# Softmax sums of the odd column: reciprocal, store and load each moved earlier in their engine's order

**Profile.** The page is one execution under the profiler, slowest core; times in us unless marked ns, Lnnn a source line. Parts: engine busy times, 40 slices in busy tenths (PEclk is TensorE's granted clock), DMA queues, the critical chain, the costliest instruction groups (busy, mean ns, idle before and its releaser), DMA issues.

```text
span 4039.0 us, 106083 instructions
## 1 busy us (share of the span) xinstructions
PE 3781.5 (94%) x37116; PEld 3231.9 (80%) x37116; DVE 3129.1 (77%) x6294; ACT 1850.6 (46%) x2332; POOL 3229.0 (80%) x2352
## 2 busy tenths in 40 slices
PE   1189999999999999999999999999999999999997
PEld 1178888888888888888888888888888888888886
DVE  8967777777777777777777777777777777777774
ACT  0034445444444444445444444444445444444443
POOL 1058888888888888888888888888888888888885
PEclk9999999999999999999999999999999999999998
DMA  9666666666666666676676666667666666666664
GB/s 414 284 158 185 175 191 182 182 192 172 190 178 187 189 175 190 175 191 182 179 193 173 189 179 186 190 172 191 176 191 183 178 190 175 191 178 186 190 164 121
DMA packets 439547, 764.18 MB, mean 189 GB/s; under 512 B 69964, under 2 KB 108748, under 8 KB 437452
## 3 DMA queue, kind: packets, MB, share of 16 engines
q1 hardware_dynamic: 393976, 741.93, 64.9%
q10 hardware_dynamic: 45536, 21.79, 2.1%
HBM read 272.44 MB, written 84.16 MB: 88 GB/s over the span
## 4 chain that ended last, share of the span: by engine, by line
PE 36%; SPq 31%; DMA 12%; DVE 7%; POOL 7%; issue 7%; DVEq 0%; ACT 0%; POOLq 0%; ACTq 0%
SPq L285 21%; PE psum L991 15%; DMA rsum_all<-rsum_rows 10%; SPq L293 6%; PE psum L1040 6%; PE psum L1012 6%; PE psum L1053 5%; POOL og_lo L472 3%; POOL og L468 3%; DVE gn_stats L692 3%; SPq L298 2%; DVE stage_q L774 2%; SPq L278 1%; PE psum L1068 1%; DMA xs<-in_x_dram 1%
## 5 line engine op out<-in xcount | busy, mean ns | idle before, releaser
L754 DVE TENSOR_REDUCE neg_max<-psum 128x2 f32<-128x512 f32 x2048 | 1308.9, 681 | 244.0 <-PE psum L1040 243.9
L480 POOL TENSOR_TENSOR key_sums<-probs 128x1024 f32<-128x1024 f32 x512 | 1226.2, 2395 | 293.7 <-ACT probs L540 292.0
L540 ACT ACTIVATE probs<-psum 128x1024 f32<-128x1024 f32 x1024 | 1050.1, 1025 | 609.7 <-PE psum L1053 608.7
L1040 PE MATMUL psum<-ks,qs 97*128 97x256 f32 x4096 | 665.4, 285 | 10.2 <-DMA ks<-stage_k 7.3
L1053 PE MATMUL psum<-qs,ks 99*128 99x256 f32 x4096 | 668.6, 286 | 5.5 <-ACT probs L540 3.7
L1040 PEld LDWEIGHTS psum<-ks,qs 97*128 97x128 f32 x4096 | 597.5, 191 | 63.2 <-issue 9.4
L1053 PEld LDWEIGHTS psum<-qs,ks 99*128 99x128 f32 x4096 | 563.3, 192 | 7.7 <-ACT probs L540 4.8
L1068 PE MATMUL psum<-probs,v 128*32 128x256 f32 x8192 | 498.5, 384 | 1.8 <-issue 1.8
L468 POOL TENSOR_TENSOR og<-og_raw,rsum_all 128x512 f32<-128x512 f32 x256 | 327.5, 1279 | 154.6 <-DMA rsum_all<-rsum_rows 148.3
L796 DVE RECIPROCAL rsum<-psum 128x128 f32<-128x128 f32 x256 | 243.7, 952 | 248.9 <-PE psum L1083 248.9
L472 POOL TENSOR_TENSOR og_lo<-og,og_hi 128x512 fp32r<-128x512 f32 x256 | 330.2, 1290 | 120.3 <-ACT og_hi L556 120.1
(11 more groups left out here) (138 smaller groups left out, 7923.1 us busy)
## 6 DMA issues: line engine op xcount, KB each, us to landing
qs<-stage_q SPq DMA_DIRECT2D x1536, 128.0 KB, 2.4
ks<-stage_k SPq DMA_DIRECT2D x1530, 128.0 KB, 2.7
xs<-in_x_dram SPq DMA_DIRECT2D x16, 4096.0 KB, 20.6
xt<-in_x_dram SPq DMA_DIRECT2D x128, 512.0 KB, 4.0
xb<-in_x_dram SPq DMA_DIRECT2D x128, 512.0 KB, 3.5
rsum_all<-rsum_rows SPq DMA_DIRECT2D x256, 256.0 KB, 3.1
out_dram<-xb SPq DMA_DIRECT2D x128, 512.0 KB, 2.9
rsum_rows<-rsum ACTq DMA_DIRECT2D x256, 64.0 KB, 2.4
```

Of the source, the lines that this page charges most:

```text
L480: nc.gpsimd.tensor_tensor(key_sums[:, m, :, :], probs[:, m, 0, :, :], probs[:, m, 1, :, :], ALU.add)\
L540: nc.scalar.activation(probs[:, unit // 2, unit % 2, :, :].rearrange("p g q -> p (g q)"), st_psum.rearrange("p b n -> p (b n)"), ACT.Exp). ...
L754: nc.vector.tensor_reduce(neg_max[:, :, unit + 4 * h], sm_psum[:, h, :].rearrange("p (q k) -> p q k", q=NQ), X, ALU.max, negate=True).then ...
L1040: last = nc.tensor.matmul(sm_psum[:, h, q * S:(q + 1) * S], qs[par][0:ROWS_MAX, head, col * S + q * P:col * S + (q + 1) * P], ks[par][0:RO ...
```

**Timings so far.**

| what | value |
|---|---|
| time, median of 3 runs | 4037.26 us (4036.42 to 4038.19) |
| profiled execution, its own time | 4040.76 us |
| profiled execution, span | 4039.0 us |
| granted TensorE clock, mean | 0.995 |
| PE busy | 3781.5 us, 94% |
| POOL busy | 3229.0 us, 80% |
| DVE busy | 3129.1 us, 77% |
| ACT busy | 1850.6 us, 46% |
| DVE reciprocal (L796) | 256 times, mean 952 ns |
| DVE maximum (L754) | 2048 times, mean 681 ns |
| POOL key sums (L480) | 512 times, mean 2395 ns |
| store of rsum, issue to landing | 256 times, 64 KB, median 2.4 us |
| load of rsum_all, issue to landing | 256 times, 256 KB, median 3.1 us |

**Reference program.**

```python
m_norm = (m - mu) * jax.lax.rsqrt(var + EPS) * ln_w + ln_b      # m = groupnorm(x), (1, 256, 256, 256)
q = _to_heads(m_norm @ wq.T, B, s, i, h, d)                      # h = 8 heads of d = 32
k = _to_heads(m_norm @ wk.T, B, s, i, h, d)
v = _to_heads(m_norm @ wv.T, B, s, i, h, d)
gate = jax.nn.sigmoid(_to_heads(m_norm @ wg.T + bg, B, s, i, h, d))
...
logits = jnp.einsum('bihqd,bihkd->bihqk', q, k) / jnp.sqrt(jnp.asarray(d, q.dtype))
...
attn = jax.nn.softmax(logits, axis=-1)
o = jnp.einsum('bihqk,bihkd->bihqd', attn, v)
o = o * gate * mv
o = jnp.transpose(o, (0, 1, 3, 2, 4)).reshape(B, i, s, h * d)
o = o @ wo.T + bo
...
x = x + _L0_conv_ref(_gn(x), ...)
```

**Modification.** Three orders change, all for the odd column c - 1 of the pair before. On VectorE its reciprocal moves from behind the second unit of maxima to the start of the iteration. On the ScalarE queue its store moves from behind the second unit of exponentials to ahead of it. On the sync queue its load moves to the start of the iteration, ahead of the store of an output pair and of the stacking of k's first block; k's four blocks then follow one another.

```diff
--- before.py
+++ after.py
@@ -330,14 +330,12 @@
             load_x(3)
 
             def body(pair, half, par, first, left):
+                if not first:
+                    load_rsum(2 * pair - 1, 1)
                 if not (isinstance(pair, int) and pair < 2):
                     store_out(pair - 2, par)
                 if left >= 1:
-                    stack_k(pair + 1, 1 - par, (0,))
-                if not first:
-                    load_rsum(2 * pair - 1, 1)
-                if left >= 1:
-                    stack_k(pair + 1, 1 - par, (1, 2, 3))
+                    stack_k(pair + 1, 1 - par, range(4))
 
                 sp.wait_ge(s_stored[par], 16 * half + 1)
                 load_residual(pair, half, par)
@@ -631,9 +629,8 @@
                 exps(c, 0)
                 if not first:
                     og_hi(c - 2, 0)
+                    store_rsum(c - 1, 1)
                 exps(c, 1)
-                if not first:
-                    store_rsum(c - 1, 1)
                 exps(c, 2)
                 if left >= 1:
                     drain_hi("g", 0, pair + 1, 1 - par)
@@ -838,14 +835,14 @@
 
             def body(pair, half, par, first, left):
                 c = 2 * pair
+                if not first:
+                    reciprocal(c - 1)
                 maxes(c + 1, 0)
                 if left >= 1:
                     if not first:
                         drain("k", 1, pair + 1, 1 - par)
                     drain("v", 0, pair + 1, 1 - par)
                 maxes(c + 1, 1)
-                if not first:
-                    reciprocal(c - 1)
                 maxes(c + 1, 2)
                 if left >= 1:
                     drain("v", 1, pair + 1, 1 - par)
```

**After the run.** Run time went up by 0.6%.

The changed kernel took 4061.78 us (median of 6 runs, 4058.25 to 4069.71), the kernel before in the same comparison 4037.73 us. The ratio is 1.006, with a 95% interval of 1.0047 to 1.0073: slower by 24 us, where a gain of about 25 us was forecast. The profiled execution after the change spans 4056.3 us against 4039.0, with the same granted clock (0.995). Lines of the kernel have moved: L1037, L1050 and L1009 after are L1040, L1053 and L1012 before, L466 is L468, L470 is L472, L751 is L754.

A forecast was written before the change was run, and what follows sets the result against it. The prediction took TensorE, busy 94% of the span, to bound the loop. Gains of 0.15 us and perhaps 0.05 us made 0.2 us over 126 pairs, about 25 us: 4013 us, range 3988 to 4037 us.

The forecast's parts named there:

- a gain of about 25 us: Whole loop: 0.2 us a pair over 126 pairs, from the second output job of a pair starting earlier.
- the transfers are the same in number and size: Transfers of the changed kernel: their number and size stay as before; no cost in us was given for them.
- TensorE bounds the loop: Whole loop: TensorE is busy for 94% of the span, and one pair of columns takes about 29.5 us.
- The load landed before the key sums ended: Load of the reciprocal sums: should land before GpSimd's key sums end, moving og and og_lo earlier by about 1.0 us.
- The drain zt_lo then did set the start of the output job: Second output job: also needs the PSUM bank freed by zt_lo, which ended at 2027.06; the job started at 2027.27.
- 0.15 us for the end of its wait for og_lo: Second output job of a pair: gain of about 0.15 us, as the zt_lo drain's bank still limits it.
- 0.05 us for a zt_lo that is no longer held up by og_hi on ScalarE: ScalarE: perhaps 0.05 us more a pair because og_hi no longer stands before zt_hi.
- the second term: ScalarE: the perhaps 0.05 us more a pair from og_hi no longer standing before zt_hi.
- the strongest way to a loss: VectorE: 0.4 us delay in maxima and k and v drain reaches TensorE, 0.15 us net, 4056 us; chance of slower 0.10.

**Why the prediction was wrong.**

**The main cause.** The change made the sync queue reach k's last stacked block later, which TensorE needs for the second unit of logits 2 us after the output job that the change frees. Measured from the pair's mask load, that block landed at 20.30 us before and at 20.63 us after, and TensorE's wait for it grew from 7.3 us (7 times) to 49.8 us (77 times), with the weight loads' idle time before the same matmuls going from 9.4 to 71.7 us. With the sync queue alone back in its old order the loss was nearly gone (4041.87 us against 4036.61 for the kernel before). With the 512 KB output store taken out of k's way and all else as changed, the kernel took 3981.29 us.

**The step that failed: "the transfers are the same in number and size".** The forecast used this to leave the sync queue out of the costs. The same transfers in another order do not take the same time. k's twelve issues took 7.49 us a pair before and 7.85 us after, 0.36 us more; the issue of the load itself took 0.06 us less (0.64 to 0.58), and the 0.30 us that remain are the lateness of k but for 0.03 us. Nothing was added behind the issues: from its last issue on, k's last block took 2.57 us before (17.73 to 20.30) and 2.58 us after (18.05 to 20.63). In the kernel with k's first block between load and store, the issues took 0.73 us on average with the store's 512 KB in flight and 0.60 us with neither store nor load in flight. A large transfer in flight is not enough for it: with the load alone in flight they took 0.60 us too, and with the store first and the load right behind it the first three took 0.61 us with both in flight. As a sum of twelve they are slowest where the store follows the load (7.85 and 7.76 us for twelve), less so where the store goes first (7.49, 7.35 and 7.56), and least where the store comes after k (7.31 in both such kernels). That the load and the store are adjacent is not the reason, since separating them by k's first block left 4055.42 us. Why an issue gets longer, no run here shows. One rival stands untested. In 100 pairs of each of the seven traces, 1113 of the 1289 k issues over 0.65 us started between 12.1 and 15.2 us after the mask load, and at 12.7 us the ScalarE queue begins to issue its two 8 KB transfers of `shift` (the rows that carry the maxima into q's operand). In that stretch a k issue took 0.63 us on average with the store behind k, 0.64 us in the kernel before, where the store had landed (11.99 us), 0.69 us with the store first and the load right behind it, and 0.70 and 0.74 us in the two kernels in which the store was still in flight. No run moves the transfers of `shift`.

**A wrong premise beside it: "TensorE bounds the loop".** The forecast took this from a busy share of 94%. The chain of the kernel before lay on TensorE for 36% of the span and on the issues of the sync queue for 31%. The mask load waits for q's drain (126 times), q's and k's blocks are issued behind it, the second unit of logits needs k's last block, and the next q job comes behind those logits. Whenever the logits wait for k, each 0.1 us of the sync queue is 0.1 us of the pair.

**The slack that was never read.** TensorE's logits follow the landing of k by 0.23 us when they wait for it (20.63 to 20.86). Before the change k landed at 20.30 us and the logits started at 20.74, so there was 20.74 - 20.30 - 0.23 = 0.21 us of slack on average; 32 of the 100 pairs had none. With k unmoved, an earlier output job could thus bring the logits forward by 0.21 us and no more; with k later by 0.33 us the logits had to start 0.12 us later, and they did. The rest of the pair, from the logits on, was 0.06 us longer (29.75 - 20.86 against 29.57 - 20.74). That too comes from the wait: in the kernel before, the rest is 8.89 us in the pairs whose logits wait for k and 8.80 us in the others, and the first four logits matmuls take 0.57 us instead of 0.48 us. After the change all 100 pairs wait, and the rest is 8.89 us. Together it is 0.18 us, over 126 pairs 23 us. The trace after the change shows the same dependence within itself: pairs alternate between k landing at 20.33 and at 20.92 us, since the sync queue's program jumps back to the head of its loop between the q and k blocks of every other pair, and they are 29.46 and 30.04 us long, 0.58 us for 0.59.

**What was right.** The load landed before the key sums ended, so og and og_lo followed from those: og's wait for the load fell from 148.3 to 3.9 us, and og_lo ended at 17.34 instead of 18.59 us. The drain zt_lo then did set the start of the output job. The forecast gave the job 0.15 us for the end of its wait for og_lo and 0.05 us for a zt_lo that is no longer held up by og_hi on ScalarE. The job came 0.36 us earlier (18.70 to 18.34): its distance to zt_lo's end fell by 0.14 us, and zt_lo itself ended 0.22 us earlier (18.46 to 18.24), so the second term was too small.

**What was harmless.** Taking the reciprocal ahead of the maxima delays the first of them by 0.4 us (2.76 to 3.12 us after the mask load), and the forecast named this as the strongest way to a loss. The delay is down to 0.09 us at the second unit (5.50 to 5.59) and gone at the third. It costs nothing that a trace shows: the first transposing job, behind the whole stretch in question, started 16.23 us after the mask load both before and after. With only the reciprocal and its store early, the kernel took 4041.87 us, 1.0015 times the kernel before (1.0005 to 1.0025), so what it costs, if anything, is about a fifth of the loss. With the store behind k it cost nothing: 3981.29 us with the early reciprocal and 3981.55 us without.

**Where the gain would have been.** One large transfer stood in front of both things that TensorE waited for. The kernel before with only its output store moved behind k's blocks took 3981.55 us, a gain of 1.4%: the load landed at 14.03 us instead of 15.21, k at 19.26 instead of 20.30, the output job started at 18.34 us and the logits at 20.34. The chain of waits then lies on TensorE for 92% of the span. The three moves of the change on top of it brought nothing more (3981.29 us). The store has room to be late: its issue moved from 9.08 to 17.70 us, and nothing but the load of the next residual waits for it.

The Trainium skill, "DMA: Bandwidth & Descriptors", section "Queues, rings and completion order", says that on each DMA engine the descriptors of one queue are consumed in ring order. The traces fit this, though they would look alike if the transfers only shared the DMA engines: k's first transfer landed 2.4 us after its issue with neither large transfer ahead of it (8.90 to 11.31), 2.9 us with the load ahead (9.62 to 12.50), 3.0 us with the store ahead (9.60 to 12.64) and 3.6 us with both (10.33 to 13.93), or 3.8 us where the store went first (10.34 to 14.15).

**What to carry to other kernels.**

Before a transfer is moved up in a queue, find who waits for each transfer that it overtakes or shares the queue with, and how much slack that one has; here a gain of 0.36 us met 0.21 us of slack and a transfer that had become 0.33 us later, and a freed wait turned into a loss. Do not take the busiest engine for the limit of the loop before the chain of waits says so. Where one wait of the critical engine ends by a queue, look for the transfer ahead of it that nobody waits for, and move that one back rather than the wanted one forward.

**What the runs showed of the hardware.**

The time that the sync queue takes to issue one transfer is not fixed. An issue of a 128 KB block took 0.60 to 0.63 us on average with neither load nor store in flight, 0.63 us with the 512 KB store in flight in the kernel before, and 0.73 us with it in flight where the store followed the load and k's first block; one took 0.86 us in the pair of the chain below. Its columns are start us, us, and what.

```profile
2028.76 0.61 SPq L293
2029.41 0.61 SPq L293
2030.06 0.60 SPq L293
2030.69 0.65 SPq L293
2031.38 0.86 SPq L293
2032.28 0.60 SPq L293
...
2034.20 0.61 SPq L293
2034.86 2.56 DMA ks<-stage_k
2037.42 0.23 issue
2037.65 0.73 PE psum L1037 x4
```

In the same pair the ScalarE queue issued its two transfers of `shift` from 2029.49 to 2031.34 us; in the pair before the change the two took 1.31 us. Whether the two queues slow each other is not shown.

```profile
2029.49 1.85 ACTq L546 DMA_DIRECT2D qs<-shift  x2
```

A load of 256 KB issued right behind the 512 KB store took 4.5 us to land on average, against 3.1 us with the store behind it, and 3.5 us in the kernel before, with the store and k's first block ahead of it. The queue order of transfers that cost the same bytes in all thus moved the kernel between 3981 and 4062 us, 2%, with every engine's work unchanged.
